# Layer-norm statistics of the memory stage taken during the preceding attention, its queries chunk by chunk on four banks, and other first steps in the token and attention stages

### Which function is being tuned?

```python
xs = rmsnorm(x.reshape(2048, 1280), norm_w)
h = gelu(xs @ sw1.T + sb1) @ sw2.T + sb2 + sum_over_top2(gate_e * (gelu(xs @ w1[e].T + b1[e]) @ w2[e].T + b2[e]))
h = h + attention(layernorm(h))            # 16 heads of 32, causal, width 512
n = layernorm(h)
q = (n @ W_q).reshape(2, 2048, 64)         # queries; top 8 of 64 keys in each half, top 8 of the 64 pairs
h = h + (silu(n @ gate_w) * (n @ up_w)) @ down_w + memory_experts(n, q)
```

### What was edited?

Statistics of 14 of the 16 tiles for the memory stage's norm are taken during the attention, and `w_ret` is loaded there. The memory stage's remaining normalisation is divided between VectorE and ScalarE (`x*rstd + shift`), its chunks use four banks, and each chunk's query product comes two chunks behind its transposes. In the attention the weights are loaded once the first tile's rows are in, ahead of the small inputs, and one weight's low part is moved behind two normalisations. In the token stage two of the first four squares go to VectorE, the first ten chunks use four banks, and two weight fetches are issued ahead of the wait for the scattered lists.

```diff
 # token stage
+        first_turn = turn + ps2[0:2]
+        def turn_bank(e):
+            return first_turn[e % 4] if e < PC else turn[e % 2]
...
                 pool.wait_ge(table_ready, 3)
+                fetch_w(NA)
+                fetch_w(NA + 1)
                 pool.wait_ge(scattered, TILES * 2 * 16)
                 fetch_list(0)
-                fetch_w(NA)
                 fetch_x(0)
                 fetch_list(1)
-                fetch_w(NA + 1)
                 fetch_w(NA + 2)
...
                 def squares(b):
-                    for t in range(BT):
+                    for t in range(BT) if b else range(2):
...
             def _(dve):
+                for t in range(2, BT):
+                    dve.wait_ge(x_loaded[t], 16)
...
+                    dve.scalar_tensor_tensor(out=rough, in0=x_in[:, t, :], scalar=1.0, in1=x_in[:, t, :], op0=ALU.mult, op1=ALU.mult,
+                                             accum_out=sumsq[:, t:t + 1]).then_inc(first_squares, 1)
...
-                    if e >= 2:
+                    if e >= PC:
                         pe.wait_ge(turn_free, e - 1)
+                    elif e >= 4:
+                        pe.wait_ge(turn_free, e - 3)
 # attention stage
+    LATE_AT = {DC * (tile + 2) + 2: tile for tile in range(late.tiles)}
...
             def _(sp):
+                sp.wait_ge(yrow_loaded[0], 32)
+                for n in range(2):
+                    sp.dma_start(raw[:, n, :], a["w_at0"][n]).then_inc(raw_loaded[n], 16)
                 for dst, src in ((bq, "bq"), (bk, "bk"), (mask, "mask")):
...
+                sp.wait_ge(mixed, 2 * TILES)
+                sp.dma_start(late.w[:], a["w_ret"]).then_inc(late_w_loaded, 16)
...
+                def late_stats(tile):
+                    dve.wait_ge(h_added, tile + 1)
+                    dve.bn_stats(late_stat[:, tile, :], h[:, tile, :]).then_inc(late_stat_ready, 1)
+                    dve.wait_ge(late_stat_ready, tile + 1)
+                    dve.bn_aggr(late.moment[:, tile, :], late_stat[:, tile, :]).then_inc(late_moment_ready, 1)
...
                 stats(range(0, PT))
-                split_low(0)
                 normalise(0)
                 normalise(1)
+                split_low(0)
                 low(0)
...
+                    if n in LATE_AT:
+                        late_stats(LATE_AT[n])
 # memory stage
+    four = [bank[0], bank[1], bank[4], bank[7]]
...
+    def turn_bank(e):
+        return four[e % 4] if e < NBLK * DC else turn[e % 2]
...
     def scalar(act, early):
-        act.wait_ge(small_in, 48)
-        nc.scalar.activation(wq[:, 0], wq_raw, ACT.Copy).then_inc(wq_high, 1)
+        def normalise(j, t):
+            tile = ORDER[j] * BT + t
+            act.wait_ge(shift_ready, 1 if tile < late.tiles else 2)
+            nc.scalar.activation(xn[:, tile, :], h[:, tile, :], ACT.Identity, bias=shift[:, tile:tile + 1],
+                                 scale=rstd[:, tile:tile + 1]).then_inc(xn_high, 1)
...
+        normalise(0, 2)
+        normalise(0, 3)
+        nc.scalar.activation(wq[:, 0], wq_raw, ACT.Copy).then_inc(wq_high, 1)
         for j in range(NBLK):
             for k in range(DC):
                 high(j, k)
-            if j < AHEAD:
-                split_high(j)
-            act.wait_ge(q_done, j + 1)
...
+                if k < 2 and j + 1 < NBLK:
+                    normalise(j + 1, 2 + k)
+                if k == 2 and j:
+                    take_query(j - 1)
+                if k == 3 and 1 <= j <= AHEAD:
+                    split_high(j - 1)
+        take_query(NBLK - 1)
...
-        stats(0)
-        stats(1)
+        shifts(slice(0, late.tiles))
+        normalise(0, 0)
+        normalise(0, 1)
+        last_stats()
         dve.wait_ge(wq_high, 1)
         dve.tensor_tensor(wq[:, 1], wq_raw, wq[:, 0].bitcast(F32), ALU.subtract).then_inc(wq_ready, 1)
         for j in range(NBLK):
-            normalise(j)
-            if j >= 1:
-                low(j - 1)
...
+            for k in range(DC):
+                low(j, range(k, k + 1))
...
+                if k < 2 and j + 1 < NBLK:
+                    normalise(j + 1, k)
+                if k == 3 and 1 <= j <= AHEAD:
                     split_low(j - 1)
...
-        for j in range(NBLK):
-            turn_block(j, ORDER[j])
-            pe.wait_ge(xT_ready, (j + 1) * DC)
...
+        for e in range(NBLK * DC):
+            turn_block(e // DC, ORDER[e // DC], range(e % DC, e % DC + 1))
+            if e >= 2:
+                query_chunk((e - 2) // DC, (e - 2) % DC)
+        query_chunk(NBLK - 1, DC - 2)
+        query_chunk(NBLK - 1, DC - 1)
```

More of the change, by code:

```diff
@@ L895, in turn_chunk @@
                         pe.wait_ge(xn_ready, b * BT + BT)
-                    if e >= 2:
+                    if e >= PC:
                         pe.wait_ge(turn_free, e - 1)
+                    elif e >= 4:
+                        pe.wait_ge(turn_free, e - 3)
                     for t in range(BT):
-                        ins = pe.transpose(turn[e % 2][:, t * P:(t + 1) * P], x_in[:, t, kc * P:(kc + 1) * P], ident[:])
+                        ins = pe.transpose(turn_bank(e)[:, t * P:(t + 1) * P], x_in[:, t, kc * P:(kc + 1) * P], ident[:])
                     ins.then_inc(turned, 1)
@@ L1019, in _, with attention_stage @@
                 layer2(NA + NB - 1)
-def attention_stage(nc, h, ident, place, weight, ysort, bound, a):
+def attention_stage(nc, h, ident, place, weight, ysort, bound, late, a):
     HEADS, HD = 16, 32
@@ L1138, in attention_stage @@
         bound_ready = s.sem("bound_ready")
+        late_w_loaded = s.sem("late_w_loaded")
+        late_stat_ready = s.sem("late_stat_ready")
+        late_moment_ready = s.sem("late_moment_ready")
+        late_step = s.sem("late_step")
+        late_ready = s.sem("late_ready")
         def batch_of(tile):
@@ L1151, in _ @@
                     sp.dma_start(dst[:], a[src].partition_broadcast(P)).then_inc(small_in, 16)
-                for n in range(4):
-                    if n >= 2:
-                        sp.wait_ge(w_ready, n - 1)
+                for n in range(2, 4):
+                    sp.wait_ge(w_ready, n - 1)
                     sp.dma_start(raw[:, n % 2, :], a["w_at0"][n]).then_inc(raw_loaded[n % 2], 16)
@@ L1180, in _, with late_scale @@
                 batches = [range(0, PT), range(PT, LEAD)] + [range(x, x + 1) for x in range(LEAD, TILES)]
+                def late_scale(tile):
+                    one = slice(tile, tile + 1)
+                    pool.wait_ge(late_moment_ready, tile + 1)
+                    pool.tensor_scalar(late_shifted[:, one], late.moment[:, one, 1], 1e-5, None, ALU.add).then_inc(late_step, 1)
+                    pool.wait_ge(late_step, tile + 1)
+                    pool.tensor_tensor(late.rstd[:, one], late_shifted[:, one], minus_half[:, one], ALU.pow).then_inc(late_ready, 1)
                 for tiles in batches:
@@ L1190, in _ @@
                             fetch_rows(tile + YRING)
+                    if tiles.start >= LEAD + 2:
+                        late_scale(tiles.start - LEAD - 2)
+                for tile in range(TILES - LEAD - 2, late.tiles):
+                    late_scale(tile)
+                pool.wait_ge(late_ready, late.tiles)
             @block.scalar
@@ L1506, in _, with memory_mlp_stage @@
                         pe.matmul(turn[0][:, 0, 0:3], ones[:], size_total[:], start=True, stop=True).then_inc(mean_done, 1)
-def memory_mlp_stage(nc, h, ident, a, s, bank, plan):
+def memory_mlp_stage(nc, h, ident, late, a, s, bank, plan):
     part = Part()
@@ L1538, in memory_mlp_stage @@
     wq = s.sb("wq", [P, 2, DC * P], F32R, at=plan["mem_wq"])
[L1539 to L1543, removed]
+    LAST = TILES - late.tiles
+    moment, rstd = late.moment, late.rstd
+    stat = s.sb("stat", [P, LAST, 6], at=small)
+    shifted = s.sb("shifted", [P, LAST], at=small)
+    minus_half = s.sb("minus_half", [P, LAST], at=small)
+    shift = s.sb("shift", [P, TILES], at=small)
     xn = s.sb("xn", [P, TILES, D], at=plan["mem_xn"])
@@ L1572, in memory_mlp_stage @@
     coef = s.sb("coef", [P, RING, DUO], at=small)
-    wq_raw = found[:, 0, 0, 0:DC * P]
+    wq_raw = late.w[:]
     small_in = s.sem("small_in")
@@ L1580, in memory_mlp_stage @@
     rstd_ready = s.sem("rstd_ready")
-    xn_ready = s.sem("xn_ready")
+    shift_ready = s.sem("shift_ready")
+    xn_low = s.sem("xn_low")
+    xn_high = s.sem("xn_high")
     turned = s.sem("turned")
@@ L1620, in sync @@
     def sync(sp, early):
-        for dst, src in ((wq_raw, "w_ret"), (keys[:], "keys"), (steps[:], "steps")):
+        for dst, src in ((keys[:], "keys"), (steps[:], "steps")):
             sp.dma_start(dst, a[src]).then_inc(small_in, 16)
@@ L1633, in gpsimd @@
         pool.wait_ge(const, 2)
-        for j in range(NBLK):
[L1635 to L1642, removed]
+        pool.wait_ge(moment_ready, LAST)
```

(96 more changed lines are left out.)

20 lines of the change are left out of this document (14 added, 6 removed).

### What did one profiled run look like?

The page is one execution under the profiler, slowest core; times in us unless marked ns, Lnnn a source line. Parts: engine busy times, 40 slices in busy tenths (PEclk is TensorE's granted clock), DMA queues, the critical chain, the costliest instruction groups (busy, mean ns, idle before and its releaser), DMA issues.

```text
span 2264.5 us, 37437 instructions
## 1 busy us (share of the span) xinstructions
PE 2128.6 (94%) x14662; PEld 1798.2 (79%) x14662; DVE 1456.3 (64%) x3056; ACT 867.7 (38%) x1412; POOL 544.1 (24%) x506
## 2 busy tenths in 40 slices
PE   6999799999995999977999999999999999999999
PEld 4777799999984888855888878888877777778887
DVE  4445576777755677555699999985565555575442
ACT  4332566666642443313333333333332222222221
POOL 0122445455514110000243434420000000080000
PEclk9999899999997999978999999999999999999999
DMA  4110677877755221001576767763221111231000
GB/s 169 47 47 1 214 266 259 278 262 267 265 178 186 88 68 49 2 23 54 193 274 237 256 235 251 266 217 140 73 57 36 34 32 29 57 108 38 19 19 19
DMA packets 81086, 300.76 MB, mean 133 GB/s; under 512 B 14800, under 2 KB 15312, under 8 KB 79632
## 3 DMA queue, kind: packets, MB, share of 16 engines
q0 software_dynamic: 41168, 177.70, 23.1%
q1 hardware_dynamic: 39744, 120.67, 15.6%
HBM read 271.48 MB, written 14.25 MB: 126 GB/s over the span
## 4 chain that ended last, share of the span: by engine, by line
PE 33%; DVE 15%; issue 3%; ACT 1%; DMA 1%; SPq 0%; DVEq 0%; POOL 0%; ACTq 0%; POOLq 0%
PE mem_bank L2634 7%; PE mem_bank L97 7%; PE mem_bank L98 6%; PE mem_bank L99 6%; PE mem_bank L2645 4%; DVE h L1863 2%; DVE mem_found L1845 2%; DVE mem_w L1761 2%; PE mem_bank L2419 1%; DVE mem_hid L1883 1%; DVE mem_hidT L1892 1%; PE mem_bank L2405 1%; PE mem_bank L2175 0%; DVE mem_xT L1756 0%; SPq L2251 0%
## 5 line engine op out<-in xcount | busy, mean ns | idle before, releaser
L97 PE MATMUL tok_ps<-tok_xT,tok_w 128*128 128x256 f32 (+1 forms) x770 | 239.9, 312 | 1.9 <-DVE tok_xT L684 1.9
L98 PE MATMUL tok_ps<-tok_xT,tok_w 128*128 128x256 f32 (+1 forms) x770 | 235.4, 306 | 0.0
L99 PE MATMUL tok_ps<-tok_xT,tok_w 128*128 128x256 f32 (+1 forms) x770 | 235.4, 306 | 0.0
L97 PE MATMUL mem_bank<-mem_xT,mem_w 128*128 128x512 f32 x512 | 201.3, 393 | 0.0
L99 PE MATMUL mem_bank<-mem_xT,mem_w 128*128 128x512 f32 x512 | 199.5, 390 | 0.0
L98 PE MATMUL mem_bank<-mem_xT,mem_w 128*128 128x512 f32 x512 | 199.2, 389 | 0.0
L676 DVE TENSOR_TENSOR tok_w<-tok_landing,tok_w 128x1792 fp32r<-128x1792 f32 x65 | 131.5, 2026 | 94.1 <-ACT tok_w L592 93.8
L1650 POOL DMA_INDIRECT mem_found<-in_experts,mem_row x128 | 132.8, 1038 | 236.4 <-DVE h L1863 209.2
L2634 PE MATMUL mem_bank<-ter_xT,ter_w 128*128 128x512 f32 x704 | 161.0, 389 | 0.2
L97 PEld LDWEIGHTS tok_ps<-tok_xT,tok_w 128*128 128x128 f32 x770 | 147.5, 192 | 9.6 <-issue 2.3
L2634 PEld LDWEIGHTS mem_bank<-ter_xT,ter_w 128*128 128x128 f32 x704 | 131.9, 188 | 28.7 <-issue 1.3
(11 more groups left out here) (326 smaller groups left out, 5574.0 us busy)
## 6 DMA issues: line engine op xcount, KB each, us to landing
mem_raw<-in_w_mlp SPq DMA_DIRECT2D x64, 768.0 KB, 5.7
tok_x_in<-in_x SPq DMA_DIRECT2D x16, 640.0 KB, 5.8
ysort<-tok_ybuf SPq DMA_DIRECT2D x38, 256.0 KB, 5.9
at_sized<-in_w_ter SPq DMA_DIRECT2D x12, 704.0 KB, 4.4
ter_raw<-in_w_ter SPq DMA_DIRECT2D x33, 256.0 KB, 3.0
at_raw<-in_w_at SPq DMA_DIRECT2D x8, 1024.0 KB, 6.2
at_raw<-at_qT SPq DMA_DIRECT2D x128, 64.0 KB, 2.0
at_raw<-at_kT SPq DMA_DIRECT2D x64, 64.0 KB, 2.0
```

The costliest lines, as they stand in the source:

```text
L97: pe.matmul(out, left[0], right[0], start=start, stop=False)
L98: pe.matmul(out, left[0], right[1], start=False, stop=False)
L99: return pe.matmul(out, left[1], right[0], start=False, stop=stop)
```

### How fast was the old version?

| | |
|---|---|
| time, median of 3 | 2269.19 us (2264.49 to 2276.79) |
| profiled execution: its time, its span | 2266.34 us, 2264.5 us |
| busy over the span | PE 94%, DVE 64%, ACT 38%, POOL 24% |
| attention, 720 to 1000 us: busy | PE 274.14, DVE 185.14, ACT 103.43 us; granted clock 0.98 |
| phase change, 240 to 270 us: busy | PE 20.76, DVE 19.91, ACT 19.30 us; granted clock 0.72 |
| attention's start, 680 to 700 us: busy | PE 0.00, DVE 6.46, ACT 1.91 us; 238 GB/s moved |
| memory's start, 1000 to 1060 us: busy | PE 32.72, DVE 36.30, ACT 14.67 us (sums of three stretches); granted clock 0.64, 0.67, 0.84 |

### What did the forecast say?

TensorE was taken as the bound, busy nearly throughout, so only shortening its four waits where stages begin or change phase counts: 12 + 6 + 3.5 + 1.5 - 2 = 21 us, 2269 to 2248 us, range 2238 to 2259.

### Faster or slower?

Change in run time: -1.4%.

| | before | after |
|---|---|---|
| time, median | 2268.78 us | 2236.46 us |
| profiled execution: its time, its span | 2266.34, 2264.5 us | 2236.45, 2234.6 us |
| ratio after / before | | 0.9856, 95% interval 0.9833 to 0.9879 |

(One execution of four took 4191.87 us; the ratio leaves it out, and nothing here explains it.)

A forecast was written before the change was run, and what follows sets the result against it.

The forecast's parts named there:

- The memory stage's start: Memory stage: first transpose near 1014.5 us, end near 1049 instead of the last query's copy at 1061.26; 12 us saved.
- 30 us of work and 4 of pauses and tail: Memory stage on TensorE: 64 transposes at 10 to 16 us plus 48 query matmuls at 11 to 20, most waits covered.
- the starts of the four blocks: Memory stage before the change: TensorE goes block by block, blocks starting at 1020.96, about 1026, 1037.17 and 1046 us.
- The attention's start: Attention start: second tile's rows, awaited until 694.93 us beside 2 MB of weights, come earlier; 6 us saved.
- the weights come 3 us later: Attention start: with rows earlier, weights land 3 us later and the weight split ends last; within the 6 us.
- The token stage's start: Token stage: chunk pairs every 2.68 us on two banks fall to 1.97 us; five pairs save 3.5 us.
- the squares: Token stage: moving squares gains nothing, as the tiles land just ahead of ScalarE.
- The phase change: Token stage, 7.62 us TensorE wait for gathered tokens: weights fetched earlier leave the transfers freer, 1.5 us saved.
- Statistics in the attention: Attention: 14 statistics of about 0.85 us on VectorE, mostly in its idle time, cost 2 us.

### Why was the prediction right in its direction and too small?

The main cause of the gain of 32.3 us (29.9 between the two profiled spans): before the change, TensorE's start in the memory stage was held by VectorE, which took the norm's statistics between the low parts, and by query products that waited for a whole block. With the statistics taken beside the attention and each chunk's product two chunks behind its transposes, TensorE goes through the same 112 instructions with 2.2 us of pauses instead of 13.0, and does them in 21.3 us instead of 27.3. Together with a first wait of 4.7 instead of 11.0 us, this stage's start gave 23.3 us of the 29.9 by which the profiled span fell. "The stretch" below is the time from its first transpose to the copy of its last query, 40.3 us before and 23.5 after. With all statistics taken in the memory stage again 14 us of the 23.3 were lost, with the products block by block 12.8, and with two banks instead of four 1.2; the first two overlap, as their sum is more than the gain. The division of the normalisation between VectorE and ScalarE and the early load of `w_ret` were not taken out alone, so what they add to this is not shown.

Point by point:

- **The memory stage's start, forecast at 12 us: the step that failed.** The forecast put the first transpose near 1014.5 us without gains ahead of it. Measured, it comes 16.8 us earlier, at 1004.18, of which 10.1 us had been gained ahead: 1014.3, so that part was right. It then allowed 30 us of work and 4 of pauses and tail; measured were 21.3 and 2.2, a stretch of 23.5. The term that was mis-sized is the work, by 8.7 of the 10.5 us: it took about the middle of the 21 to 36 us that the durations at full and at half clock give (1.25 and 1.97 us for eight transposes, 0.23 and 0.43 us from one product to the next). The kernel before already did the same 112 instructions in 27.3 us at a mean clock of 0.76, so 30 was more than its own slow start needed. In the changed kernel TensorE runs at half clock only in the first block, and the window from 1008 to 1014 us already shows 0.94, those behind it 1.00. This stage's start gave 11.3 us more than forecast, as much as the time of the whole; that the two are equal is chance, as the other misses below cancel.
- **What the clock is worth.** With products block by block the stretch took 36.3 us at a clock of 0.79; with its pauses filled by idle transposes 31.8 us, and 10.8 us without real work in both. So some 4.5 of the 12.8 us are clock and the rest pauses. The Trainium skill, TensorE: Matmul & The Clock Gate, section "What's actually happening", states that the array's clock is gated to half by how little it has been used recently; here the trace agrees, with the same code at 0.79 with pauses and 0.93 with filled ones.
- **The clock was not the whole of it.** In the kernel before, idle transposes raised the clock from 0.76 to 0.87 and shortened the real work from 27.3 to 23.4 us, but the stretch only from 40.3 to 39.0, and the time stayed the same (ratio 0.9999): where VectorE sets the pace, a faster TensorE waits longer.
- **A misreading on the way.** The forecast called 1020.96, 1026, 1037.17 and 1046 us the starts of the four blocks. The blocks start at 1020.96, 1034.04, 1044.29 and 1051.88; the other three times are those at which the second pair of chunks of the first, second and third block begins, behind a wait. The sum did not use them. Read rightly, they show that every block had two waits on VectorE, one ahead of its second pair (3.22, 2.10, 1.03 and 1.03 us) and one of 1.41 us ahead of its products: the 13.0 us of pauses.
- **The attention's start, forecast at 6 us: right in size, not in every step.** From the token stage's last gelu to the first exponential 59.2 us became 52.8, so 6.4. The rows of the second tile come at 686.2 instead of 694.9 us, 5.3 us of the difference by the stage itself, and the first products at 697.15 instead of 706.97. The forecast had the weights come 3 us later and their split end last. But ScalarE began the first weight's high part 20.4 us after that gelu in both kernels, and in both the first products waited 1.41 us for a low part of the transposed chunks. What the forecast did not have: from the end of the statistics to the normalisation it took 1.3 instead of 3.1 us, as GpSimd's short operation no longer ran beside a weight's low part (0.24 instead of 2.09 us). So the size is in part luck.
- **The token stage's start, forecast at 3.5 us: 5.6.** The same kind of error in size. Pairs of chunks were priced at 1.97 us, the duration on two banks with pauses; without pauses they take 1.3 us from the third on, and the router's matmuls begin at 0.40 instead of 0.59 us. As forecast the squares gained nothing: the first transpose comes 0.5 us later.
- **The phase change, forecast at +1.5 us: wrong in sign, 1.7 us lost in this pair of profiles.** The forecast had the early weights leave the transfers freer. The lists that name the tokens now queue behind a weight: from the second list's issue to the first gather 5.95 us instead of 3.2, and 3.5 with the fetches put back. The Trainium skill, DMA: Bandwidth & Descriptors, section "Two DMAs through the same engine are not ordered", states that descriptors within one queue of an engine start in order; the trace agrees so far as the list, on the same queue, waits while what was issued ahead of it is under way; a share of the bandwidth taken by the weight would look the same. Whether the time of the whole suffers is not settled: 2237.7 us with the fetches put back, 2236.5 without.
- **Statistics in the attention, forecast at -2 us: nothing lost.** From the first to the 57th exponential it is 239.9 us before and 239.5 after, and 239.5 with the statistics taken out again.
- **Behind the memory stage's start 3.5 us go again**, which the forecast did not have. Its loop from first to last silu took 537.0 us before and 539.5 after, and from there to the last sigmoid of the ternary MLP it was 633.8 and 634.8 us. Of the eight kernels, all with the same code there, the two with the old start of the memory stage took 537.0 and 538.0 us for the loop and the six with the new one 538.5 to 541.0; from the loop to the last sigmoid all took 633.2 to 637.0. So a cost of the new start of 1 to 3 us is possible; it is not shown, and no cause can be named.

### What carries over to other kernels?

Price work that loses its pauses at the full clock's durations, read from the same instruction where TensorE ran on, not at those of the stretch as it was; the pauses and the clock are two terms, and here the second was about half as large as the first. Find out first which engine sets the pace: as long as VectorE did, a clock of 0.87 instead of 0.76 was worth 1.3 us of a stretch of 40, and 12 us of VectorE work moved into an engine's idle time beside another stage were free. Interleave a dependent product a chunk or two behind its operands before spending banks: here the interleaving was worth 12.8 us and the two added banks 1.2, each taken out alone.

### What did the runs show of the hardware?

Adding 64 idle transposes to the memory stage's start in the kernel before left the kernel's time the same (ratio 0.9999), and 51 put into the pauses of the changed kernel with products block by block shortened the stretch by 4.5 us: work that nobody needs can pay by the clock it keeps. Transposes alone raised the clock: 28 idle ones, issued when TensorE had nothing else, began at a granted clock of 0.50 (1014 to 1016.5 us) and ended at 0.89 (1016.5 to 1019), and the eight real transposes behind them took 1.09 us, where those of the kernel before took 1.97. GpSimd's addition on 128x2 elements took 2.09 and 2.17 us in the kernel before, where VectorE's low part of a weight ran beside it and ended when it did, and 0.24 us in the changed kernel's first group, where none ran. Two small gathers of lists let the next gather go 2.8 us later when a weight gather issued 4 to 6 us ahead of them was still under way. And phase B of the token stage (the routed experts), with the same code and data, took from 412.5 to 419.8 us in the eight profiles, a scatter larger than several of the terms of this sum, so single differences of 2 us in the time of the whole say little here. The three profiles above 415 us are all of kernels with the early weight fetches, but so are two below it, 412.8 and 414.4: whether the fetches have a part in it is open.
